# Stencil and expert adapter over 32 batches: TensorE's down projection ahead of the second half of the up projection, gelu in two buffers ahead of the bias added to x

**Profiler page.** How to read it: one execution, slowest core, us unless ns; L and a number is a source line. 1 busy time by engine, 2 the same in 40 slices (tenths; PEclk the granted TensorE clock), 3 DMA queues, 4 the chain that set the end, 5 groups by cost and what they waited for, 6 DMA issues and landing times.

```text
span 652.9 us, 12912 instructions
## 1 busy us (share of the span) xinstructions
PE 604.8 (93%) x3889; PEld 461.7 (71%) x3889; DVE 596.9 (91%) x920; ACT 550.0 (84%) x1005; POOL 557.6 (85%) x460
## 2 busy tenths in 40 slices
PE   2058899999999999999999999999999999999994
PEld 2025777787777777778877777777878777877782
DVE  4938789999999999999999999999999999999975
ACT  4437688989989888898998888889899888888974
POOL 1524789999999999999999999999999999999951
PEclk9988899999999999999999999999999999999998
DMA  8897656667776666666777666666667776666452
GB/s 307 259 254 250 162 141 158 191 190 206 209 204 165 191 186 177 175 183 189 201 209 209 171 183 189 182 176 174 191 197 209 209 180 175 193 186 178 101 179 96
DMA packets 38369, 123.84 MB, mean 190 GB/s; under 512 B 8745, under 2 KB 9296, under 8 KB 33616
## 3 DMA queue, kind: packets, MB, share of 16 engines
q1 hardware_dynamic: 28848, 89.55, 37.7%
q0 software_dynamic: 9216, 33.56, 29.6%
q10 hardware_dynamic: 288, 0.52, 0.3%
HBM read 51.74 MB, written 38.31 MB: 138 GB/s over the span
## 4 chain that ended last, share of the span: by engine, by line
PE 88%; DMA 4%; SPq 3%; POOL 2%; ACT 1%; DVE 1%; issue 0%; DVEq 0%; POOLq 0%; ACTq 0%
PE x_ps L545 43%; PE y_ps L582 17%; PE x_ps L592 16%; PE y_ps L584 8%; PE x_ps L560 2%; PE y_ps L517 1%; DMA c_yp<-in_L_cond_B_grid_dram 1%; DMA U<-D 1%; DMA comb_dram<-staged 1%; SPq L197 1%; SPq L194 1%; POOL c_c L279 1%; POOL C L323 0%; POOL Yp L330 0%; DVE g L804 0%
## 5 line engine op out<-in xcount | busy, mean ns | idle before, releaser
L323 POOL TENSOR_TENSOR C<-f,W 128x1024 f32<-128x1024 f32 x64 | 162.1, 2533 | 5.1 <-ACT W L392 0.8
L330 POOL TENSOR_TENSOR Yp<-u,c_yp 128x1024 f32<-128x1024 f32 x64 | 151.9, 2374 | 0.0
L582 PE MATMUL y_ps<-comb,hT 128*128 128x512 f32 x256 | 131.0, 593 | 0.8 <-ACT hT L481 0.8
L592 PE MATMUL x_ps<-xT,downT 128*128 128x512 f32 x256 | 115.2, 593 | 0.7 <-ACT xT L460 0.7
L584 PEld LDWEIGHTS y_ps<-wide,xbT 128*128 128x128 f32 x512 | 64.1, 140 | 67.5 <-issue 67.5
L384 ACT ACTIVATE u_ps<-f,dts 128x1024 f32<-128x1024 f32 x64 | 71.3, 1115 | 35.7 <-DVE V L766 35.6
L790 DVE SCALAR_TENSOR_TENSOR y_ps<-y_ps,neg_mean,gamma 128x512 f32<-128x512 f32 x128 | 90.2, 751 | 4.5 <-ACT spent L440 4.5
L739 DVE TENSOR_TENSOR Z<-u_ps,c_z 128x1024 f32<-128x1024 f32 x64 | 78.1, 1220 | 15.5 <-ACT u_ps L384 15.3
L804 DVE SCALAR_TENSOR_TENSOR g<-y_ps,rstd,beta 128x512 f32<-128x512 f32 x128 | 89.7, 742 | 1.1 <-POOL rstd L337 0.7
L440 ACT ACTIVATE spent<-y_ps,neg_mean 128x512 f32<-128x512 f32 x128 | 86.9, 692 | 0.0
L766 DVE TENSOR_TENSOR V<-u_ps,D 128x1024 f32<-128x1024 f32 x64 | 78.4, 1225 | 8.9 <-DVE u_ps L762 0.5
(11 more groups left out here) (101 smaller groups left out, 1220.8 us busy)
## 6 DMA issues: line engine op xcount, KB each, us to landing
f<-in_x_dram SPq DMA_DIRECT2D x32, 1024.0 KB, 4.8
U<-D POOLq DMA_DIRECT2D x64, 512.0 KB, 5.1
out_dram<-g SPq DMA_DIRECT2D x64, 512.0 KB, 2.7
comb<-comb_dram SPq DMA_DIRECT2D x32, 258.0 KB, 4.3
comb_dram<-staged SPq DMA_DIRECT2D x18, 258.0 KB, 2.6
c_xp<-in_L_cond_B_grid_dram SPq DMA_DIRECT2D x1, 1024.0 KB, 4.8
c_xm<-in_L_cond_A_grid_dram SPq DMA_DIRECT2D x1, 1024.0 KB, 6.9
c_yp<-in_L_cond_B_grid_dram SPq DMA_DIRECT2D x1, 1024.0 KB, 8.9
```

The lines of the kernel that those rows point to most:

```text
L323: pool.tensor_tensor(out=C[:, h, :, :], in0=f[:, k, :, J], in1=W[:, :, :], op=ALU.mult).then_inc(s["c_done"], 1)
L330: pool.tensor_tensor(out=Yp[:, h, :, 0:n], in0=u[:, k, :, lo:lo + n], in1=c_yp[:, :, lo:lo + n], op=ALU.mult).then_inc(s["y_done"], 1)
L582: pe.matmul(y_ps[t][:, :], hT[:, t * P:t * P + P], comb[:, k, 0:DD], start=True, stop=False, skip_group_check=True)
L592: last = pe.matmul(x_ps[(CB + k) % 2][:, :], downT[:, c, :], xT[:, c, :], start=(c == 0), stop=(c == CB - 1))
```

**Old kernel.**

| | before |
|---|---|
| time, median of 3 runs | 654.55 us (653.1 to 657.34) |
| profiled execution: its own time, its span | 654.75 us, 652.9 us |
| busy: TensorE matmul / VectorE / GpSimd / ScalarE | 604.8 / 596.9 / 557.6 / 550.0 us |
| chain that ended last, share of TensorE | 88% |
| 300.00 to 318.10 us of the span: busy TensorE / VectorE / GpSimd / ScalarE | 18.10 / 17.61 / 17.19 / 16.47 us |
| granted TensorE clock there | 1.00 |
| xT (L460) x128, xbT (L478) x124, gelu (L481) mean of one | 609, 707, 690 ns |

**Reference program.**

```python
df = -gradv_Af + gradvv_Bf * 0.5                 # first and second differences of A*f and B*f
x = jnp.maximum(f + df * dt[:, None, None], 0.0)
hidden = jax.nn.gelu(jnp.einsum('bsd,ad->bsa', x, down_W) + down_b, approximate=False)
expert_out = jnp.einsum('bsa,boa->bso', hidden, expert_W[idx]) + expert_b[idx][:, None, :]
hidden = jnp.where(valid[:, None, None], expert_out, hidden) + domain_emb[idx][:, None, :]
y = jnp.einsum('bsa,da->bsd', hidden, up_W) + up_b + x
out = (y - mean(y)) * jax.lax.rsqrt(var(y) + 1e-5) * ln_gamma + ln_beta
```

**Patch.** In TensorE's body the down projection of batch b comes directly after stencil half 1, ahead of the up projection of b-1 for t = 2, 3. It starts when three chunks of `xT` are there and waits for the fourth ahead of the last of its products. In ScalarE's body gelu comes ahead of the four `xbT` instructions. `hT` has two buffers, and gelu waits for the up projections of batch b-2. The waits ahead of `xbT` stay as they were.

```diff
-        hT = sb("hT", [A, S])
+        hT = sb("hT", [A, 2, S])
...
                     scale_half(b + 1, 1 - k, 1)
+                act.wait_ge(s["h_ready"], b + 1)
+                if known(b, 2):
+
+                    act.wait_ge(s["y_ready"], (b - 1) * T)
+                act.activation(hT[:, k, :], x_ps[(CB + k) % 2][:, :], ACT.Gelu, bias=vecT[:, V_DOWNB:V_DOWNB + 1]).then_inc(s["hid_ready"], 1)
+                if not last:
                     act.wait_ge(comb_in[k], batch_combs(b, k))
                     if known(b):
 
                         act.wait_ge(s["y_ready"], b * T)
                     act.wait_ge(s["x_taken"], b * CB + CB)
                     for c in range(CB):
                         act.activation(xbT[:, c, :], xT[:, c, :], ACT.Identity,
                                        bias=comb[:, k, DD + c:DD + c + 1]).then_inc(s["xb_ready"], 1)
-                act.wait_ge(s["h_ready"], b + 1)
-                act.activation(hT[:, :], x_ps[(CB + k) % 2][:, :], ACT.Gelu, bias=vecT[:, V_DOWNB:V_DOWNB + 1]).then_inc(s["hid_ready"], 1)
                 if not last:
                     centre_weights(b + 1, 1 - k, 1)
...
-                    pe.matmul(y_ps[t][:, :], hT[:, t * P:t * P + P], comb[:, k, 0:DD], start=True, stop=False, skip_group_check=True)
+                    pe.matmul(y_ps[t][:, :], hT[:, k, t * P:t * P + P], comb[:, k, 0:DD], start=True, stop=False, skip_group_check=True)
...
             def down(b, k):
 
-                pe.wait_ge(s["x_taken"], b * CB + CB)
+
+                pe.wait_ge(s["x_taken"], b * CB + 3)
                 for c in range(CB):
+                    if c == CB - 1:
+                        pe.wait_ge(s["x_taken"], b * CB + CB)
                     last = pe.matmul(x_ps[(CB + k) % 2][:, :], downT[:, c, :], xT[:, c, :], start=(c == 0), stop=(c == CB - 1))
                 last.then_inc(s["h_ready"], 1)
 
             def body(b, k):
-                for h in range(2):
-                    stencil(b, k, h)
-                    if known(b):
-                        up(b - 1, 1 - k, h)
+                stencil(b, k, 0)
+                if known(b):
+                    up(b - 1, 1 - k, 0)
+                stencil(b, k, 1)
                 down(b, k)
+                if known(b):
+                    up(b - 1, 1 - k, 1)
```

**Forecast.** The prediction took TensorE, 18.1 us a batch, as the bound before, and a loop of waits of 20.5 us a batch after the change: 654.6 + 72 (30 x 2.4) + 1 is about 728 us, range 714 to 740.

**Outcome.** New time over old: 1.1213, so slower.

The changed kernel takes 734.67 us (median of 4 runs, 729.86 to 736.51) against 653.98 us for the kernel before on the same chips. The ratio is 1.1213, with a 95% interval of 1.1183 to 1.1243: 12% slower, where 728 us were forecast. The profiled execution's span is 734.6 us, against 652.9 us.

A forecast was written before the change was run, and what follows sets the result against it.

The forecast's parts named there:

- TensorE was the bound, and the change takes no work from it: Steady loop: TensorE busy for all 18.10 us a batch, work only reordered, so no batch below 18.1 us.
- The size of the ring: Loop of waits across one batch, through down, up half, xbT and third chunk: 20.5 us against 18.1, 2.4 us more.
- Gelu leaves ScalarE's path into the longer wait: ScalarE: gelu's 0.69 us and its idle 0.42 us leave the path, but only into the longer wait for the up half.
- TensorE would idle 2.4 us a batch, mostly ahead of down: Steady loop: TensorE idles 2.4 us a batch, mostly ahead of the down projection, and ScalarE ahead of xbT.
- The first passage and the ends: Loop closed for some 30 batches at 2.4 us each, 72 us, with 1 us more at the end.
- The end of the kernel: Last batch: its bias is added on VectorE after the up half, which now ends where down ended; 1 us.
- The strongest way to the other side: xbT in effect finds its buffer free, loop not closed, stall before down absorbed: 654 us; chance of within 1% 0.04.

**Why the prediction was right, and where it missed.**

**The main cause.** In the changed kernel the time is set by a ring of waits that closes once per batch: down projection, the second half of the up projection (the up half), xbT, the weights W and the statistics on ScalarE, the next batch's first chunks, scalings and statistics, its third chunk, next down projection. It is 20.61 us long, where TensorE's own work takes 18.12 us a batch and was the bound before. What closes it is xbT's single buffer, which ScalarE may refill only when the second up half of the batch before has read it, with that half now behind the down projection. Giving xbT a second buffer, and changing nothing else in the changed kernel, brought it from 734.7 to 678.7 us, and a batch to 18.76 us. Moving W out of the ring instead, with the same work and one buffer, brought it to 699.95 us and a batch to 19.49 us.

**TensorE was the bound, and the change takes no work from it.** Right. It was busy for 18.10 of 18.10 us over a batch, so no order of the same work could gain in the steady loop. One reading beside it was off: the idle time ahead of TensorE's large groups was said to be under 1 us on the page, which has 2.6 us ahead of the transposes of Ym. That is a single wait, near 64 us, and no part of the loop.

**The size of the ring.** Forecast from rows of the kernel before: first to third eviction 7.57, one eviction 0.6, down 3.60, up half 2.59, xbT 2.55, W and statistics 3.59, together 20.5 us. Measured 20.61 us. Lengths taken from rows of one stretch were enough, since a ring has no idle time in it that could absorb anything. The part that grew most is from the start of down to the start of xbT: 306.80 - 300.42 = 6.38 us, where down and the up half were put at 6.19. The Trainium skill, in Perfetto Trace Analysis, Optimization Strategy, says that a gap that repeats on the engine that ought to be full can mean that there is too little SBUF or PSUM for the next tile. This trace agrees: 1.58 us ahead of every down projection went to 0.3 or 0.4 us with one more tile for xbT.

**Gelu leaves ScalarE's path into the longer wait.** Right: it runs at 304.16 us in time in which ScalarE would wait for the up half anyhow. With TensorE's new order alone, gelu left behind xbT, the kernel took 750.48 us and a batch 21.20 us.

**TensorE would idle 2.4 us a batch, mostly ahead of down.** Roughly: 1.59 us ahead of down, and 0.45 us in the second half of the stencil, for a product of GpSimd that comes late because W comes late. The second was not foreseen; it costs nothing of its own, since the ring doesn't pass through it.

**The first passage and the ends were mis-sized.** The forecast had 30 passages of 2.4 us, 72 us, and 1 us for the end. From the first xbT instruction of each batch in the two traces, the 81.7 us between the spans divide so: 29 passages x 2.49 = 72.3 us in the steady loop; 6.7 us in the first passage from batch 0 to batch 1, 24.67 against 18.01 us; 1.5 us ahead of it; and 1.3 us behind the last.

The 1.5 us ahead of it, forecast at nothing: the first xbT starts at 76.01 us instead of 74.52, as it now stands behind gelu, and gelu waits for the first down projection. The load of gelu's table moves with gelu, but runs in that wait:

```profile
73.61 1.28 ACT L476 ACT_TABLE_LOAD   x1
75.43 0.69 ACT L476 ACTIVATE hT<-x_ps,vecT 128x512 f32<-128x512 f32 x1 [0.53 <-PE x_ps L599]
```

The first passage's 6.7 us, forecast at 2.4, are the largest miss. TensorE has made the first down projection earlier (from 71.79 us, before from 73.64) and so comes early to a term, U, that a DMA still adds to. It waits 3.46 us for it (first line), against 0.28 us before (second line):

```profile
80.28 1.12 PE L549 MATMUL x_ps<-wide,U 128*128 128x128 f32 x4 [3.46 <-DMA U<-D]
79.05 0.66 PE L545 MATMUL x_ps<-wide,U 128*128 128x128 f32 x4 [0.28 <-DMA U<-D]
```

In the busy times by stretch (stretch, length, busy time and count of TensorE, its weight loads, VectorE, ScalarE, GpSimd; granted clock, DMA share, GB/s) the clock goes with that pause from 1.00 to 0.50 of full speed, where it stayed at 1.00 in the kernel before:

```profile
74.00:78.00 4.00, 2.82 (x18) 1.96 (x16) 4.00 (x8) 3.47 (x6) 2.77 (x4) 1.00 0.69 173
78.00:82.00 4.00, 1.72 (x8) 1.72 (x9) 1.94 (x2) 1.69 (x2) 2.67 (x2) 0.67 1.03 203
82.00:86.00 4.00, 4.00 (x22) 4.00 (x21) 0.00 (x0) 0.60 (x1) 2.45 (x2) 0.50 0.64 232
```

The term U starts 80.28 - 79.05 = 1.2 us later than before, and the chunk finished behind it is taken out 86.61 - 82.56 = 4.05 us later; the 2.8 us in between are the same products at the lower clock.

**The end of the kernel: about the size, another cause.** That the last batch's bias is added on VectorE after the up half was named. In the trace that ends at 718.86 us, while TensorE waits 2.69 us for gelu:

```profile
717.18 1.68 DVE L784 TENSOR_SCALAR xbT<-xT,comb 128x512 f32<-128x512 f32 x4 [6.61 <-PE y_ps L588]
...
719.77 1.12 PE L586 MATMUL y_ps<-comb,hT 128*128 128x512 f32 x2 [2.69 <-ACT hT L476]
...
721.27 1.91 PE L586 MATMUL y_ps<-comb,hT 128*128 128x512 f32 x2
```

In the last batch ScalarE's program makes the statistics of the second up half ahead of gelu, and that up half now comes after down. Before, the statistics ran beside the down projection. Yet the last up projection starts no later than before, counted from the last xbT on ScalarE: 21.37 us against 21.49. What grew is the time from its first row tile to its fourth, 719.77 to 725.45 us, 5.7 us against 4.0 (639.46 to 643.45): behind the 2.69 us wait the granted clock fell again, to 0.50 from 722 to 724 us, where it stayed at 1.00 before. These 1.7 us are more than the whole 1.3, so by the trace the end grew through the clock, for which the forecast had no term.

**The strongest way to the other side** was a ring that doesn't close, the stall ahead of down absorbed, and the time level at 654 us. With the second buffer for xbT that ring doesn't close, and the kernel still isn't level: 678.7 against 655.5 us, 18.76 us a batch. TensorE still waits 0.3 or 0.4 us for the third chunk ahead of down. In the trace of that run a second ring is 18.75 us long: down, gelu, xbT behind it, W, statistics, the next chunks, down. The forecast took gelu's move to be free, and didn't ask what it ties once the first ring is open. No run took this second ring apart.

**What to carry to other kernels.**

Before two pieces of work are swapped on one engine, write down who waits for each of them, and follow the waits through every engine's program order until they come back to the swapped pieces; if they do, add up the lengths round the ring, divide by the batches that it spans, and compare with the work of the busiest engine. A single-buffered tile is a place where such a ring can close: here hT got a second buffer, while xbT, read by the very up half that was moved, kept one. The same swap of gelu and xbT cost 37 us with TensorE's old order and gave 16 us back with the new one, so the two halves of such a change are timed apart before either is judged. And when one ring has been opened, the next longest takes over: here 18.75 us, still above the 18.1 us of work of the busiest engine.

**What the runs showed of the hardware.**

The DMA that adds D to U, 512 KB each time, took 5.1 us from issue to landing in the kernel before (median of 64), and 5.5 us where only ScalarE's order had changed; it rose from 1% to 12% of the chain that ended last, though no transfer had been added or enlarged.

TensorE's granted clock stayed at 1.00 (2.4 GHz) through the steady loop of the changed kernel, with a pause of 1.6 us ahead of every down projection. Behind the 3.46 us pause near the start it was at 0.50 (1.2 GHz) for the stretch from 82 to 86 us, and a group of four transposes took 1.06 us there in place of 0.60. Behind the 2.69 us pause near the end it was at 0.50 from 722 to 724 us, and a pair of the up projection's products took 1.91 us in place of 1.02.
